# Attention and experts over pairs of sequences: two stacks of query and key parts, filled from SBUF, causal masks on VectorE, engines reordered

**Profiler page.** How to read it: one execution, slowest core, us unless ns; L and a number is a source line. 1 busy time by engine, 2 the same in 40 slices (tenths; PEclk the granted TensorE clock), 3 DMA queues, 4 the chain that set the end, 5 groups by cost and what they waited for, 6 DMA issues and landing times.

```text
span 1293.2 us, 34346 instructions
## 1 busy us (share of the span) xinstructions
PE 1091.6 (84%) x10614; PEld 883.5 (68%) x10614; DVE 924.0 (71%) x2799; ACT 787.4 (61%) x1456; POOL 570.0 (44%) x901
## 2 busy tenths in 40 slices
PE   3467888888899889889898888989888889988796
PEld 3456677767777677767777766777766777766675
DVE  5245677777877777878777777778777777767674
ACT  2224566666765667767656666756667675656676
POOL 0434544445455445553544445354444544544330
PEclk7678899999999999999999999999999998989998
DMA  4545344555533455555334555434455553445400
GB/s 135 93 93 97 77 83 80 91 106 97 94 88 84 69 97 106 106 89 101 85 82 74 99 106 93 92 85 92 77 91 106 100 92 84 91 63 102 79 26 17
DMA packets 110451, 113.92 MB, mean 88 GB/s; under 512 B 16584, under 2 KB 102224, under 8 KB 110416
## 3 DMA queue, kind: packets, MB, share of 16 engines
q1 hardware_dynamic: 110416, 113.48, 46.2%
HBM read 79.35 MB, written 33.55 MB: 87 GB/s over the span
## 4 chain that ended last, share of the span: by engine, by line
PE 55%; DMA 20%; SPq 11%; ACT 7%; issue 5%; DVE 1%; POOL 0%; ACTq 0%; DVEq 0%; POOLq 0%
PE bank L501 19%; DMA QS<-q_parts 19%; PE bank L443 12%; SPq L372 10%; PE bank L457 5%; PE bank L489 5%; PE bank L473 5%; PE bank L454 4%; ACT L870 4%; PE bank L425 3%; PE bank L434 1%; PE bank L463 1%; DMA QS<-max_row 1%; ACT table L870 1%; ACT act_e L797 1%
## 5 line engine op out<-in xcount | busy, mean ns | idle before, releaser
L1066 DVE SCALAR_TENSOR_TENSOR mix<-act_e,w_tok,mix 128x256 f32<-128x256 f32 x448 | 238.3, 589 | 2.2 <-ACT act_e L797 2.0
L1271 POOL TENSOR_SCALAR_AFFINE_SELECT w_nat<-w_nat 128x512 f32<-128x512 f32 x256 | 164.8, 657 | 139.4 <-ACT w_nat L780 139.3
L780 ACT ACTIVATE w_nat<-bank 128x512 f32<-128x512 f32 x256 | 141.6, 594 | 136.9 <-PE bank L473 136.9
L501 PE MATMUL bank<-ew_hi,x2T_hi 128*128 128x512 f32 x512 | 223.2, 436 | 1.6 <-ACT act_e L797 1.6
L501 PE MATMUL bank<-ew_lo,x2T_hi 128*128 128x512 f32 x512 | 203.0, 396 | 0.0
L501 PE MATMUL bank<-ew_hi,x2T_lo 128*128 128x512 f32 x512 | 202.5, 396 | 0.0
L1015 DVE TENSOR_REDUCE neg_max<-bank 128x4 f32<-128x512 f32 x128 | 86.7, 691 | 152.3 <-PE bank L457 152.2
L797 ACT ACTIVATE act_e<-bank 128x512 f32<-128x512 f32 x256 | 144.9, 593 | 54.0 <-PE bank L501 53.7
L1020 DVE CUSTOM_DVE_ANT_0 unused<-bank,cst 128x128 f32<-128x128 f32 x512 | 115.6, 287 | 81.6 <-PE bank L457 78.8
L454 PE MATMUL bank<-causal_b,ident_b 128*128 128x512 bf16 x128 | 66.2, 517 | 96.2 <-DMA QS<-q_parts 83.8
L756 ACT ACTIVATE xT_hi<-bank 128x512 fp32r<-128x512 f32 x32 | 19.1, 598 | 176.3 <-PE bank L425 176.3
(11 more groups left out here) (136 smaller groups left out, 2501.1 us busy)
## 6 DMA issues: line engine op xcount, KB each, us to landing
KS<-k_parts SPq DMA_DIRECT2D x192, 128.0 KB, 4.5
QS<-q_parts SPq DMA_DIRECT2D x192, 128.0 KB, 7.6
k_parts<-k_part SPq DMA_DIRECT2D x32, 384.0 KB, 2.4
q_parts<-q_part SPq DMA_DIRECT2D x32, 384.0 KB, 4.1
x_in<-in_x_dram SPq DMA_DIRECT2D x32, 256.0 KB, 2.9
c_in<-in_ctx_dram SPq DMA_DIRECT2D x32, 256.0 KB, 2.7
x_res<-in_x_dram SPq DMA_DIRECT2D x32, 256.0 KB, 3.9
out_dram<-y SPq DMA_DIRECT2D x32, 256.0 KB, 2.5
```

The source lines that it names most:

```text
L501: last = mm(bank[:, :], l, r, start=n == 0, stop=n == len(terms) - 1)
L780: nc.scalar.activation(eT[:, u, :, :], banks[T_BANK[u]][:, :].rearrange("p (g t) -> p g t", g=4), ACT.Exp).then_inc(exp_ready, 1)
L1066: ins = v.scalar_tensor_tensor(out=mix[:, s, :], in0=term, scalar=w, in1=mix[:, s, :], op0=ALU.mult, op1=ALU.add)
L1271: g.affine_select(eT[:, u, :, :], eT[:, u, :, :], pattern=[[0, 4], [1, P]], compare_op=ALU.is_ge, fill=0.0, base=0, channel_multiplier=-1) ...
```

**Old kernel.**

| | before |
|---|---|
| median of 3 runs | 1292.02 us |
| profiled execution, its own time | 1294.94 us |
| its span | 1293.2 us |
| TensorE matmul (PE) busy | 1091.6 us, 84% |
| VectorE (DVE) busy | 924.0 us, 71% |
| ScalarE (ACT) busy | 787.4 us, 61% |
| GpSimd (POOL) busy | 570.0 us, 44% |
| mean granted TensorE clock | 0.936 |
| DMA, mean rate | 88 GB/s |
| chain that ended last | PE 55%, DMA 20%, SyncE's queue (SPq) 11%, ACT 7% |
| of it, DMA QS<-q_parts | 19% |
| of it, SPq issuing that DMA | 10% |

**Computes.**

```python
def layer(x, ctx_1024):
    q = split(einsum('btc,oc->bto', layernorm(x), wq) + bq) * 16 ** -0.5
    k = split(einsum('btc,oc->bto', ctx_1024, wk) + bk)
    v = split(einsum('btc,oc->bto', ctx_1024, wv) + bv)
    scores = where(key <= query, einsum('bhrd,bhcd->bhrc', q, k), -inf)
    o = softmax(scores) @ v                       # one block of 128 per sequence
    x = x + tanh(g_xattn) * (o @ wo.T + bo)
    t = layernorm(x)
    w, idx = top_k(softmax(t @ gate_w.T), 2)
    e = silu(einsum('nh,edh->ned', t, expert_w) + expert_b)
    return x + tanh(g_ffn) * (sum_over_2(e[idx] * w) @ combine_w.T)
```

**Change tried.** There are two `QS` and two `KS`, used by pairs in turn. So that the buffer is known when the program is built, the loop is unrolled by two. The parts go by DMA from SBUF into the stacks, with no copy in DRAM between; for that the weights and biases of queries and keys are loaded so that the 16 channels of a head lie 8 partitions apart. The stacks of pair p wait for the `scores_T` of pair p - 2. The parts' remainder is kept in place of the query or key itself (`q_rest`, `k_rest` go). All eight score units are masked by VectorE. The pipeline has 5 stages in place of 6, and the orders of all five engines, the banks and the waits for banks (`turn`) are new. In a step ScalarE switches its function table four times in place of six.

```diff
-        QS = sb("QS", [P, H, 2, P], BF16)
-        KS = sb("KS", [P, H, 2, P], BF16)
+        QS = [sb(f"QS{b}", [P, H, 2, P], BF16) for b in range(2)]
+        KS = [sb(f"KS{b}", [P, H, 2, P], BF16) for b in range(2)]
...
-        STAGES = 6
+        STAGES = 5
...
-        S_BANK = [1, 0, 2, 1, 0, 1, 2, 1]
-        T_BANK = [2, 0, 2, 1, 1, 2, 0, 1]
+        S_BANK = [1, 2, 0, 2, 1, 2, 1, 0]
+        T_BANK = [2, 1, 1, 2, 0, 1, 2, 1]
...
-        MASK_PE = (0, 1, 2, 3)
+        MASK_PE = ()
...
+        def halves(r):
+
+            return [(r - k) % 2 for k in range(STAGES)]
+
         def run_steps(eng, step):
 
-            for i in range(1, STAGES):
-                step(i)
-            with eng.Fori(STAGES, NPAIR) as i:
-                step(i)
+            first = STAGES + 1 + (NPAIR - STAGES - 1) % 2
+            for i in range(1, first):
+                step(i, i)
+            with eng.Fori(first, NPAIR - 1, 2) as i:
+                step(i, first)
+                step(i + 1, first + 1)
             for i in range(NPAIR, NPAIR + STAGES - 1):
-                step(i)
+                step(i, i)
...
-            def keep_queries(p):
-                wait_alone(sp, q_stacked, 96 * p)
-                wait_alone(sp, q_split, 4 * p + 4)
-                sp.dma_start(q_kept_dram[:], q_part[:]).then_inc(q_kept, 16)
...
-            def stack(dst, dram, order, done):
+            def stack(dst, part, order, done):
 
                 for t, n in enumerate(order):
                     sp.dma_start(dst[t * HD:(t + 1) * HD].rearrange("p (h a) s t -> p h (a s t)", a=KC),
-                                 dram[:].rearrange("(h d) n a t -> n d h (a t)", d=HD)[n]).then_inc(done, 16)
-
-            def stack_queries(p):
-                wait_alone(sp, q_kept, 16 * p + 16)
-                wait_alone(sp, st_done, 8 * p)
-                stack(QS, q_kept_dram, (0, 0, 0, 1, 1, 2), q_stacked)
...
+                                 part[:, n].rearrange("p a t -> p (a t)")).then_inc(done, 16)
+
+            def stack_queries(p, b):
+                wait_alone(sp, q_split, 4 * p + 4)
+                wait_alone(sp, st_done, 8 * p - 8)
+                stack(QS[b], q_part, (0, 0, 0, 1, 1, 2), q_stacked)
...
+            def step(i, r):
                 p, on = stages(i)
+                half = halves(r)
+                if on[2]:
+                    stack_maxima(p[2], 1, half[2])
+                    load_residual(p[2])
                 if on[0]:
                     load_context(p[0])
                     load_x(p[0])
-                if on[2]:
-                    load_residual(p[2])
-                if on[1]:
-                    keep_queries(p[1])
-                    stack_keys(p[1])
-                    stack_queries(p[1])
-                if on[0]:
-                    keep_keys(p[0])
-                if on[5]:
-                    store(p[5])
-                if on[1]:
-                    stack_maxima(p[1], 0)
-                    stack_maxima(p[1], 1)
...
+                if on[1]:
+                    stack_queries(p[1], half[1])
+                    stack_maxima(p[1], 0, half[1])
+                if on[4]:
+                    store(p[4])
+                if on[0]:
+                    stack_keys(p[0], half[0])
```

More of the change, by code:

```diff
@@ L324, in _ @@
             for j, w in enumerate(attn_w):
-                sp.dma_start(w_nat[:, j], w.rearrange("(a p) c -> p a c", p=P)).then_inc(ld_first, 16)
+                if j < 2:
+                    for a in range(KC):
+                        sp.dma_start(w_nat[:, j, a, :], w[a * P:(a + 1) * P].rearrange("(h d) c -> d h c", d=HD)
+                                     ).then_inc(ld_first, 16)
+                else:
+                    sp.dma_start(w_nat[:, j], w.rearrange("(a p) c -> p a c", p=P)).then_inc(ld_first, 16)
             sp.dma_start(c_in[:], c_pairs[0]).then_inc(c_loaded, 16)
             for col, b in ((bq_col, L0_xattn_bq), (bk_col, L0_xattn_bk)):
-                sp.dma_start(col[:], b.rearrange("(a p) -> p a", p=P), allow_slow_non_contiguous=True).then_inc(ld_second, 16)
+                for a in range(KC):
+                    sp.dma_start(col[:, a:a + 1], b[a * P:(a + 1) * P].rearrange("(h d) -> d h", d=HD),
+                                 allow_slow_non_contiguous=True).then_inc(ld_second, 16)
             for row, b in ((bv_row, L0_xattn_bv), (bo_row, L0_xattn_bo)):
@@ L387, in stack_maxima, with stack_keys @@
+            def stack_keys(p, b):
+                wait_alone(sp, k_split, 4 * p + 4)
+                wait_alone(sp, st_done, 8 * p - 8)
+                stack(KS[b], k_part, (0, 1, 2, 0, 1, 0), k_stacked)
+            def stack_maxima(p, s, b):
                 wait_alone(sp, row_ready, 2 * p + s + 1)
-                wait_alone(sp, st_done, 8 * p - 4 * (1 - s))
+                wait_alone(sp, st_done, 8 * p - 8 - 4 * (1 - s))
                 for t in range(2):
-                    sp.dma_start(QS[PARTS + t:PARTS + t + 1, :, s, :], max_row[t * H:(t + 1) * H, s, :]
+                    sp.dma_start(QS[b][PARTS + t:PARTS + t + 1, :, s, :], max_row[t * H:(t + 1) * H, s, :]
@@ L444, in project, with scores @@
                 last.then_inc(done, 1)
-            def scores(p, u):
+            def scores(p, u, b):
                 s, a, m = u // 4, u // 2 % 2, u % 2
@@ L456, in scores @@
                     h = 4 * g + 2 * m + a
-                    last = mm(bank[:, g * P:(g + 1) * P], QS[0:PARTS, h, s, :], KS[0:PARTS, h, s, :],
+                    last = mm(bank[:, g * P:(g + 1) * P], QS[b][0:PARTS, h, s, :], KS[b][0:PARTS, h, s, :],
                               start=u not in MASK_PE, stop=u not in MASK_PE or g == 3)
@@ L472, in scores_T @@
                     h = 4 * g + 2 * m + a
-                    last = mm(bank[:, g * P:(g + 1) * P], KS[0:PARTS + 2, h, s, :], QS[0:PARTS + 2, h, s, :],
+                    last = mm(bank[:, g * P:(g + 1) * P], KS[b][0:PARTS + 2, h, s, :], QS[b][0:PARTS + 2, h, s, :],
                               start=True, stop=True)
@@ L578, in prepare_experts, with step @@
                 for e in range(NE):
-                    if e >= 8:
-                        pe.wait_ge(ew_lo_ready, e - 7)
-                    prepare(banks[PREP_BANK[e % 8]], 6 + e, ew_transposed)
+                    if e >= 6:
+                        pe.wait_ge(ew_lo_ready, e - 5)
+                    prepare(banks[PREP_BANK[e % 6]], 6 + e, ew_transposed)
                 pe.wait_ge(ew_lo_ready, NE)
-            def step(i):
+            def step(i, r):
                 p, on = stages(i)
+                half = halves(r)
+                if on[2]:
+                    turn((max_ready, p[1] - 1, 8, 8), (max_ready, p[1] - 1, 8, 3), (exp_ready, p[2] - 1, 8, 5))
+                    scores_T(p[2], 4, half[2])
@@ new lines, in step @@
+                    router_logits(p[3])
+                    turn((silu_ready, p[3] - 1, 8, 7), (silu_ready, p[3] - 1, 8, 5), (silu_ready, p[3] - 1, 8, 3),
+                         (silu_ready, p[3] - 1, 8, 1))
+                    expert_unit(p[3], 0)
+                if on[2]:
+                    turn((exp_ready, p[1] - 1, 8, 3), (exp_ready, p[1] - 1, 8, 2), (max_ready, p[1] - 1, 8, 7),
+                         (max_ready, p[1] - 1, 8, 5), (max_ready, p[1] - 1, 8, 1), (exp_ready, p[2] - 1, 8, 8),
+                         (exp_ready, p[2] - 1, 8, 6))
+                    scores_T(p[2], 5, half[2])
@@ new lines, in step @@
+                    scores_T(p[2], 6, half[2])
+                if on[4]:
+                    turn((q32_ready, p[0] - 1, 1, 1), (xTl_ready, p[0] - 1, 1, 1), (row_ready, p[1] - 1, 2, 1),
+                         (v_ready, p[1] - 1, 2, 2), (y_ready, p[4] - 1, 1, 1), (mTl_ready, p[4] - 1, 1, 1))
+                    transpose_mixture(p[4])
+                if on[2]:
+                    times_v(p[2], 1)
+                if on[3]:
+                    turn((silu_ready, p[3] - 1, 8, 8), (silu_ready, p[3] - 1, 8, 6), (silu_ready, p[3] - 1, 8, 4),
+                         (silu_ready, p[3] - 1, 8, 2))
+                    expert_unit(p[3], 1)
@@ new lines, in step @@
+                if on[2]:
+                    turn((exp_ready, p[2], 8, 6), (exp_ready, p[1] - 1, 8, 3), (exp_ready, p[1] - 1, 8, 2),
+                         (max_ready, p[1] - 1, 8, 7), (max_ready, p[1] - 1, 8, 5), (max_ready, p[1] - 1, 8, 1),
+                         (exp_ready, p[2] - 1, 8, 8))
+                    scores_T(p[2], 7, half[2])
+                if on[4]:
+                    turn((mTl_ready, p[4], 1, 1), (q32_ready, p[0] - 1, 1, 1), (xTl_ready, p[0] - 1, 1, 1),
+                         (row_ready, p[1] - 1, 2, 1), (v_ready, p[1] - 1, 2, 2), (y_ready, p[4] - 1, 1, 1))
+                    combination(p[4])
@@ new lines, in step @@
+                if on[1]:
+                    turn((exp_ready, p[2], 8, 8), (exp_ready, p[2], 8, 6), (exp_ready, p[1] - 1, 8, 3),
```

(282 more changed lines are left out.)

302 lines of the change are left out of this document (56 added, 246 removed).

**Predicted.** TensorE was taken to bound the kernel before; after, TensorE (31.6 us) and VectorE (30.8) both near the period. 1292 less 102 (3.3 us over 31 periods) less 4 for filling and draining gives about 1186 us, range 1140 to 1240.

**Outcome.** Faster: a run takes 5.2% less time than it did.

The changed kernel takes 1226.35 us, the median of 4 runs (1220.69 to 1232.51), where the kernel before took 1292.85 us in its runs beside it. The ratio is 0.948, with a 95% interval of 0.942 to 0.954: 5.2% faster.

What follows compares the result with a forecast made beforehand.

Steps and rivals of the forecast that it cites:

- The hole before the scores, 3.0 us a pair: TensorE idles before the mask matmul, awaiting the single query stack's refill: 96.2 us in all; two stacks remove it.
- Masks off TensorE, 2.1 us a pair: The mask matmuls leave TensorE: 66.2 us over 32 pairs, 2.1 us a pair.
- TensorE busy 31.6 us a pair: TensorE's busy time falls from 33.7 us of a 37.5 us pair to 31.6.
- 1.8 us more on VectorE, without further harm: VectorE masks four more units a pair, each by four 0.287 us operations replacing one 0.691 us reduction: 28.9 becomes 30.8 us.
- A period of 34.2 us, with 2 to 3 us of idle time: Steady time per pair of sequences, TensorE and VectorE waiting for each other through three shared banks: 3.3 us less.
- A few us from a shorter pipeline, 4 in the sum: One stage fewer shortens filling and draining by perhaps a tenth to a third of a period; 4 us counted.
- The way to the other side, 1348 us,: VectorE's 8.6 us idle a pair stays, masking adds 1.8: period 39.3 us; slower by over 1% had chance 0.07.
- ScalarE's table loads: ScalarE loses two of six table loads a pair, 2.6 us of 25; it bounds nothing.

**Why the prediction was right, and 40 us too low.**

The forecast was 1186 us, in a range of 1140 to 1240 us, and the kernel took 1226.35 us. The direction and its main reason were right. That the time lies in the range is in part luck: the hole and the ends of the pipeline gave more than forecast, the masks gave less, and the new stops of VectorE took a good part back.

**The main cause of the gain.** TensorE no longer waits for the single query stack. The kernel before with two stacks, unrolled by two and with the remainders kept in place, took 1186.98 us beside 1285.61 us for the kernel before, ratio 0.922 (0.916 to 0.928), while unrolling alone left the time where it was, ratio 1.000 (0.996 to 1.004). The whole change reached 0.948.

**Why it isn't more.** All masks on VectorE in a loop unrolled by two make VectorE stop at every branch back: 3.26 us before the first instruction of the body and 1.51 us more some 6 us later, at 12 branches. The steps with a stop take 36.9 to 38.2 us in 560 to 1060 us, those without 33.9 to 34.0. With VectorE's steps written out and nothing else changed, the stops went and the time was 1187.09 us, ratio 0.926. With four of eight masks per pair back on TensorE, in the same loop, they went as well, ratio 0.927 (0.923 to 0.932). One of the queues that fetch instructions moved 80 packets in the two kernels that have the stops (the changed one, and the old order with two stacks and all masks on VectorE), and 18 to 23 in the three unrolled kernels with four masks a pair left on TensorE. VectorE runs 114 timed instructions a step in the former and 86 in the latter. So the longer body brings the stops, and not the unrolling. Where between the two lengths they begin, and whether the place of the code counts besides its length, was not tried.

This is what the Trainium skill, "Runtime: NRT & Kernel Launch", section "Instruction fetch mechanics", states: a taken branch whose target is not in the engine's instruction window has to fetch it by DMA first. The trace agrees as far as it shows such a thing, by the place of the stops and the packets, and adds the price, 3.26 and 1.51 us. The same section of the Trainium skill says that kernels prefer full unrolling where possible. That holds here for VectorE only: with all five engines written out the kernel took 1216.33 us, 2.1% more than with VectorE alone.

**Point by point.**

- *The hole before the scores, 3.0 us a pair.* Right in kind, too small. Two stacks alone shortened the period from 37.5 to 33.6 us, by 3.9 us. What fits the rest is the clock, though it can't be changed by itself: in the kernel before TensorE is busy 1.72 of the 4.40 us before its scores, and its granted clock is then 0.53 over 3.60 us, work that would take 1.9 us at the full clock. TensorE's mean clock in the steady part rose from 0.96 to 1.00.
- *Masks off TensorE, 2.1 us a pair.* The size was wrong. Moving them to VectorE shortened a step without a stop by 0.7 us in the old order (33.6 to 32.9) and by 0.8 us in the new one (34.8 to 34.0). The 2.1 us were the busy time of the mask matmuls, and that is too much in two ways. Part of it was at the slow clock: the median one takes 607 ns there and 381 ns at the full clock. And a duration overlaps with the next matmul's: at the full clock that one starts 0.22 us after the mask matmul does, so that four cost 0.9 us.
- *TensorE busy 31.6 us a pair.* The number came true, by luck. With VectorE's stops gone it was 31.2 us (457.11 of 500 us, at 34.1 us a pair). But with two stacks and the masks still on TensorE it was already down to 31.5 us, from 33.3 before: most of the fall came with two stacks alone and the higher clock that they bring (0.96 to 1.00), which the forecast left out, and little with the masks, which it counted.
- *1.8 us more on VectorE, without further harm.* The step that failed. The forecast counted the time of the new operations, and VectorE's busy time did rise by 58 us, 1.8 us a pair. It didn't count their number: four of a pair's eight score units go from one instruction to eight each, 28 more a step, and the loop's body of two such steps makes VectorE stop at the branch back. The price is about 3.3 us in every other step (37.3 against 34.0 us on average in 560 to 1060 us). Twelve times that is 40 us. Measured by removing the stops it is 2.3% by the ratios, about 28 us, or 39 us between the two times as they stand, 1226.35 and 1187.09 us, which come from runs whose kernel before differs by 7 us. So the stops make up most of the 40 us between the forecast of 1186 us and 1226 us, or all of it.
- *A period of 34.2 us, with 2 to 3 us of idle time.* Right for the steps without a stop (34.0 us), though the idle time was a guess. Of TensorE's idle time 22.3 us in 14 steps, 1.6 us a pair, is the wait for the maxima to be written into the stack. The old order with two stacks has no such wait there.
- *A few us from a shorter pipeline, 4 in the sum.* Too small. The span less the 31 periods between the first and the last residual fell from 146.0 to 130.4 us, by 15.6 us, with five stages, the new order and the direct filling together. This offset part of what the stops cost. With the masks on TensorE in both, the new arrangement (34.8 us a pair, ratio 0.927) against the old one with two stacks (33.6 us, 0.922) comes out alike within the intervals: a longer period, made up at the ends, where the spans less 31 steady periods are 126 and 142 us.
- *The way to the other side, 1348 us,* in which VectorE's waits stay and the masks come on top, did not happen. VectorE's waits for scores were slack from a period that TensorE's hole had made long: with two stacks and the same masks the idle time before its reductions and masked maxima fell from 152.3 and 81.6 us to 38.1 and 48.0 us, and in the changed kernel it is 28.9 us for all of them.
- *ScalarE's table loads.* 64 loads fewer, 82 us less busy time. They were not removed by themselves, but ScalarE is busy for 57% of the span and bounds nothing, as forecast.

**Left open.** How the new order, the five stages and the filling from SBUF share the 1.2 us a pair that the new arrangement costs and the 16 us that it saves at the ends, and why the transfers of `x_in` take 7.0 us in place of 4.6 us in the kernel without loops.

**What to carry to other kernels.**

A wait on a single buffer can cost more than its length when TensorE's clock drops behind it (3.9 us here for a wait of 3.0), and double buffering can be worth all of a large rearrangement; try it alone first. Price a matmul that is taken away by the time from its start to the next one's start, not by its duration. When a change adds many short instructions to a loop body, or unrolls it, count instructions as well as microseconds: look for idle time that nothing releases at the first instruction of the body, in every turn, and for more packets on the instruction queue. Here such a stop was cured by a shorter body, or by writing out the one engine that had it, and better than by writing out all.

**What the runs showed of the hardware that was not expected.**

- VectorE's stop at a branch back: 3.26 us, and 1.51 us some 6 us later, in the changed kernel; 2.0 to 2.3 us in the other kernel that has it. Both move 80 packets on the instruction queue, 64 more than the kernel before, for 12 and 11 branches back.
- TensorE's granted clock was 0.53 over 3.60 us behind a stretch in which it was busy 1.72 of 4.40 us, and 0.50 over 4.00 us behind one in which it was busy 2.37 of 5.00 us. The median mask matmul took 607 ns in the kernel with this wait and 381 ns in the one without.
- A 128x512 bf16 matmul that lasts 0.38 us lets the next one start after 0.22 us at the full clock.
- Straight-line code on all engines (ratio 0.945) was slower than a loop of two steps on four of them (0.926), and a 256 KB input landed 7.0 us after its issue in place of 4.6 us.
